# Centred rows and early small keys in the prologue, expert weights as float16 halves in the epilogue of a fused attention and expert kernel

### What is the reference?

```python
x = x + cross_attention(ln(x), ctx, ctx)     # 16 heads of 16, softmax over 12,544 keys; then Wo and bo
x = x + causal_linear_attention(ln(x))       # W1, b1; no softmax; W2, b2
h = ln(x); logits = h @ wg                   # 8 experts, top 1, at most C = 16 rows for each expert
xd[e] = the rows of h that go to expert e    # 16 x 256
eo[e] = relu(xd[e] @ w1[e]) @ w2[e]          # w1: 256 x 1024, w2: 1024 x 256, all float32
x = x + gate * eo gathered back              # gate: the softmax probability of the expert chosen
```

### Which lines change?

In the prologue the rows are only centred ahead of the turn, and 1/std is applied when the queries are evicted. The small keys for the first maximum come from the high halves alone, in a product of their own (`k_first_ps`), and the queries are made ahead of the last key products. In the stream every expert's w1, and the w2 of the first 4 experts, is loaded to a staging tile, and VectorE splits it there, times 64, into a high and a low float16 half (8 operations on 128x512 for each expert, over three chunks of a loop iteration or two chunks of the head and tail). In the epilogue the dispatched rows are split into halves too, which take the 32 columns of an expert as 16 high and 16 low; `pe_up` for both groups and `pe_down` for the first run as float16 products with both halves of the weights. The high and the low part of a hidden row come out as separate rows: they are turned, and then added by a reduction on VectorE, before the relu on ScalarE and, for the first group, another split on VectorE. The second group's w2 stays float32 and is loaded at the end, 4 MB in place of 8.

```diff
-        "slot": np.broadcast_to(np.where(np.arange(E * EW) % EW < C, np.arange(E * EW), -1), (P, E * EW)),
+        "slot": np.broadcast_to(np.arange(E * EW) // EW * EW + np.arange(E * EW) % C, (P, E * EW)),
...
-        m1_sb = sb("m1_sb", [P, E, KT, F])
+        m1_hi = sb("m1_hi", [P, E, 4, 512], FP16)
+        m1_lo = sb("m1_lo", [P, E, 4, 512], FP16)
+        m2_hi = sb("m2_hi", [P, EG, 4, 512], FP16)
+        m2_lo = sb("m2_lo", [P, EG, 4, 512], FP16)
...
+        stage = ssb("stage", [P, 4, 512])
+        w_f = stage[:, 0:2, :].rearrange("p e (n d) -> p (e n) d", d=D)
+        wk_f, wv_f = w_f[:, 0:KT, :], w_f[:, KT:2 * KT, :]
+        wv_grown = m1_hi[:, 0, 0:2, :].rearrange("p a b -> p (a b)").bitcast(F32).rearrange("p (e d) -> p e d", d=D)
+        q_first = stage[:, 2, :].bitcast(FP16).rearrange("p (j r s) -> p j r s", j=NPAIR, r=PR)
+        k_first = stage[:, 3, 0:32].bitcast(FP16).rearrange("p (e k) -> p e k", e=KT)
+        kst_first = stage[:, 3, 32:160].bitcast(FP16).rearrange("p (j k) -> p j k", j=NPAIR)
...
-        m2_sb = sb("m2_sb", [P, E, FT, D])
+        m2_sb = sb("m2_sb", [P, EG, FT, D])
...
-        xd_t = sb("xd_t", [P, KT, E * EW])
+        xd_t = sb("xd_t", [P, KT, E, 2, C], FP16)
+        hid_sum = sb("hid_sum", [P, NG, 2, 4 * EG, C])
...
-        hid_t = [sb(f"hid_t{g}", [P, FT, P]) for g in range(NG)]
+        hid_t = [sb("hid_t0", [P, FT, EG, 2, C], FP16), sb("hid_t1", [P, FT, EG, 2, C])]
...
-            sp.dma_start(m1_sb[:, e, :, :], m1[e]).then_inc(pro("m1"), 16)
+            sp.dma_start(stage[:, :, :], m1[e]).then_inc(pro("experts"), 16)
+
+        def down_load(sp, i):
+
+            sp.dma_start(stage[:, :, :], m2[i]).then_inc(pro("experts"), 16)
+
+        DOWN_AT = {3: 0, 6: 1, NCH - 8: 2, NCH - 5: 3}
...
+                if first and c.it is None and c.u in DOWN_AT:
+                    down_load(sp, DOWN_AT[c.u])
...
+            pe.wait_ge(pro("consts"), 16)
+            pe_turn(pe, pro, xn, pro("xn"))
             pe.wait_ge(fast("ctx_hi"), 1)
+            pe.wait_ge(pro("wk_hi"), 1)
+            for e in range(KT):
+                product(0, wk_hi, ctx_hi, e)
+            pe.wait_ge(pro("wk_lo"), 1)
+            for e in range(KT):
+                product(0, wk_lo, ctx_hi, e)
+            pe.wait_ge(pro("wk_hi"), 2)
             for m in range(KT):
-                pe.wait_ge(pro("wk_hi"), m + 1)
                 for e in range(KT):
-                    product(m, wk_hi, ctx_hi, e)
-                pe.wait_ge(pro("wk_lo"), m + 1)
-                for e in range(KT):
-                    product(m, wk_lo, ctx_hi, e)
-                if m == 0:
-                    pe.wait_ge(pro("consts"), 16)
-                    pe_turn(pe, pro, xn, pro("xn"))
+                    mm = nc.tensor.matmul(v_ps[:, m * FIRST:(m + 1) * FIRST], wk_hi[:, e, m * P:(m + 1) * P],
+                                          ctx_hi[0][:, e, 0:FIRST], start=(e == 0), stop=(e == KT - 1))
+            mm.then_inc(pro("k_first_ps"), 1)
+            for e in range(KT):
+                product(1, wk_hi, ctx_hi, e)
+            pe_queries(pe)
+            pe.wait_ge(pro("wk_lo"), 2)
+            for e in range(KT):
+                product(1, wk_lo, ctx_hi, e)
             pe.wait_ge(fast("ctx_lo"), 1)
             for m in range(KT):
                 for e in range(KT):
...
             if first:
                 pe.wait_ge(pro("cleared"), CLEARED)
                 pe_first_keys(pe)
...
-                pe_queries(pe)
                 pe.wait_ge(pro("q_first"), 1)
                 pe_turn_queries(pe, pro, q_first, q_tp_first)
+                pe_warm(2)
                 pe_keys(pe, s, c, 1, 0)
...
+                act.wait_ge(pro("k_first_ps"), 1)
+                nc.scalar.activation(k_first[:, :, :], v_ps[:, 0:KT * FIRST].rearrange("p (m k) -> p m k", m=KT),
+                                     ACT.Copy, scale=1.0 / GROWN).then_inc(pro("k_first"), 1)
+                act.wait_ge(pro("wv"), 16)
+                nc.scalar.activation(wv_hi[:, :, :], wv_f, ACT.Copy, scale=GROWN).then_inc(pro("wv_hi"), 1)
                 act_ctx_hi(act, s, c, 1)
-                act.wait_ge(s("keys"), 1)
-                nc.scalar.activation(k_first[:, :, :], k_ps3[:, :, 0:FIRST], ACT.Copy, scale=1.0 / GROWN)\
-                  .then_inc(pro("k_first"), 1)
                 act_keys(act, s, c, 0)
-                act.wait_ge(pro("wv_grown"), 1)
-                nc.scalar.activation(wv_hi[:, :, :], wv_f, ACT.Copy).then_inc(pro("wv_hi"), 1)
                 act_queries(act, pro, q_tp_first)
                 act.wait_ge(pro("q_first"), 1)
                 nc.scalar.activation(q_rep[:, :, :, 0:NSLOT:2], q_first[:, :, :, 0:1].to_broadcast([P, NPAIR, PR, 2]),
                                      ACT.Copy).then_inc(pro("q_rep"), 1)
+                act_ctx_hi(act, s, c, 2)
                 act_keys(act, s, c, 1)
-                act_ctx_hi(act, s, c, 2)
             else:
                 act_ctx_hi(act, s, c, 0)
                 act_keys(act, s, c, 0)
...
+                dve.wait_ge(pro("moments"), 1)
+                nc.vector.tensor_scalar(xn[:, :], x_sb[:, :], moments[:, 0:1], None, ALU.subtract).then_inc(pro("xn"), 1)
                 dve.wait_ge(pro("consts"), 16)
                 nc.vector.tensor_copy(ident_q[:, :], ident)
                 dve_key_weights(dve, 0)
-                dve_normed(dve, pro, x_sb)
                 dve_key_weights(dve, 1)
                 dve.wait_ge(pro("cleared"), CLEARED)
+                dve.wait_ge(pro("rstd"), 1)
                 dve.wait_ge(pro("q_ps"), 1)
-                nc.vector.tensor_copy(q_first[:, :, :, 0], q_ps).then_inc(pro("q_first"), 1)
+                nc.vector.tensor_scalar(q_first[:, :, :, 0], q_ps, rstd[:, 0:1], None, ALU.mult).then_inc(pro("q_first"), 1)
+                dve.wait_ge(pro("q_first"), 1)
+                nc.vector.scalar_tensor_tensor(out=q_rep[:, :, :, 1], in0=q_ps, scalar=rstd[:, 0:1],
+                                               in1=q_first[:, :, :, 0], op0=ALU.mult, op1=ALU.subtract)\
+                  .then_inc(pro("q_rep"), 1)
+                dve_queries(dve, pro, q_tp_first)
                 dve_keys(dve, s, c, 0)
-                dve_queries(dve, pro, q_tp_first)
-                dve.wait_ge(pro("q_first"), 1)
-                nc.vector.tensor_tensor(q_rep[:, :, :, 1], q_ps, q_first[:, :, :, 0], ALU.subtract)\
-                  .then_inc(pro("q_rep"), 1)
                 dve_first_max(dve)
                 dve.wait_ge(s("heads_max"), 1)
                 dve_row_max(dve, s, chunk_max)
...
+        def dve_split(dve, hi, lo, quarters, last, n):
+
+            for a in quarters:
+                nc.vector.tensor_scalar(hi[:, a, :], stage[:, a, :], GROWN, None, ALU.mult).then_inc(pro("expert_hi"), 1)
+            dve.wait_ge(pro("expert_hi"), 4 * n + quarters[-1] + 1)
+            for a in quarters:
+                op = nc.vector.scalar_tensor_tensor(out=lo[:, a, :], in0=stage[:, a, :], scalar=GROWN, in1=hi[:, a, :],
+                                                    op0=ALU.mult, op1=ALU.subtract)
+            if last:
+                op.then_inc(pro("split"), 1)
+
+        def dve_experts(dve, c):
+
+            if c.it is None:
+                for at_chunk, i in DOWN_AT.items():
+                    n = i if i < 2 else E + i
+                    if c.u == at_chunk + 1:
+                        dve.wait_ge(pro("experts"), 16 * (n + 1))
+                        dve_split(dve, m2_hi[:, i], m2_lo[:, i], (0, 1), False, n)
+                    if c.u == at_chunk + 2:
+                        dve_split(dve, m2_hi[:, i], m2_lo[:, i], (2, 3), True, n)
+            elif c.u >= 2:
+                e = c.it - HEAD // RING
+                if c.u == 2:
+                    dve.wait_ge(pro("experts"), 16 * (c.it - HEAD // RING + 3))
+                quarters = {2: (0, 1), 3: (2,), 4: (3,)}[c.u]
+                dve_split(dve, m1_hi[:, e], m1_lo[:, e], quarters, c.u == RING, c.it - HEAD // RING + 2)
         def dve_centring(dve, n):
...
             dve.wait_ge(s("stats"), 1)
...
-            for e in range(E):
-                sp.dma_start(m2_sb[:, e, :, :], m2[e]).then_inc(epi(f"m2_{e // EG}"), 16)
+            for i in range(EG):
+                sp.dma_start(m2_sb[:, i, :, :], m2[EG + i]).then_inc(epi("m2_1"), 16)
...
+            nc.gpsimd.memset(hid_t[1][:, :, :, 1, :], 0.0).then_inc(epi("v_bd_zero"), 1)
...
-                act.wait_ge(epi("xd_ps"), 1)
-                nc.scalar.activation(xd_t[:, 0, :], s_ps[0][:, 0:E * EW], ACT.Copy).then_inc(epi("xd_t_a"), 1)
+                for e in range(KT):
+                    act.wait_ge(epi("xd_ps"), e + 1)
+                    nc.scalar.activation(xd_t[:, e, :, 0, :], xd_rows(e)[:, :, 0, :], ACT.Copy, scale=ROWS_DOWN)\
+                      .then_inc(epi("xd_hi"), 1)
...
-                    nc.scalar.activation(hid[g][:, 0:F // 2], s_ps[g][:, 0:F // 2], ACT.Relu)\
```

(167 more changed lines are left out.)

### What did one profiled run look like?

The page is one execution under the profiler, slowest core; times in us unless marked ns, Lnnn a source line. Parts: engine busy times, 40 slices in busy tenths (PEclk is TensorE's granted clock), DMA queues, the critical chain, the costliest instruction groups (busy, mean ns, idle before and its releaser), DMA issues.

```text
span 336.6 us, 14580 instructions
## 1 busy us (share of the span) xinstructions
PE 324.9 (97%) x6275; PEld 260.2 (77%) x6278; DVE 95.0 (28%) x191; ACT 251.0 (75%) x318; POOL 65.5 (19%) x72
## 2 busy tenths in 40 slices
PE   6899999999999999999999999999999999989995
PEld 2678888888888888888888888888888888766352
DVE  7423343422112131313131313121222212054521
ACT  4588888888788889888888888888888887811120
POOL 7422121212121121212121212121212120020000
PEclk9799999999999999999999999999999999999999
DMA  6357733337455373373554642824643422039910
GB/s 191 99 176 244 200 101 113 116 123 234 134 178 179 109 238 120 109 249 107 148 199 138 212 146 80 274 82 140 218 131 104 130 78 95 4 100 423 424 59 19
DMA packets 35701, 52.42 MB, mean 156 GB/s; under 512 B 6740, under 2 KB 26964, under 8 KB 33620
## 3 DMA queue, kind: packets, MB, share of 16 engines
q1 hardware_dynamic: 35380, 51.76, 46.2%
q10 hardware_dynamic: 288, 0.20, 0.2%
HBM read 32.52 MB, written 0.13 MB: 97 GB/s over the span
## 4 chain that ended last, share of the span: by engine, by line
PE 92%; DVE 3%; ACT 1%; DMA 1%; issue 1%; ACTq 0%; DVEq 0%
PE o_ps L483 27%; PE k_ps L431 20%; PE v_ps L447 19%; PE s_ps L468 16%; PE s_ps L1278 2%; DMA c_sb<-in_consts 1%; ACT weights_f L646 1%; PE k_ps L1297 1%; PE v_ps L1297 1%; DVE wk_lo L734 1%; PE s_ps L540 1%; PE k_ps L514 0%; PE s_ps L1227 0%; DVE attn L1079 0%; PE o_ps L1195 0%
## 5 line engine op out<-in xcount | busy, mean ns | idle before, releaser
L646 ACT ACTIVATE weights_f<-s_ps 128x1024 f32<-128x1024 f32 x196 | 189.9, 1021 | 41.0 <-PE s_ps L468 40.4
L392 POOL TENSOR_TENSOR ctx_lo<-ctx_f,ctx_hi 128x512 f16<-128x512 f32 x49 | 56.6, 1156 | 211.4 <-ACT ctx_hi L622 211.4
L483 PE MATMUL o_ps<-weights_f,v_st 128*17 128x128 f32 x3136 | 96.1, 273 | 0.2 <-ACT weights_f L646 0.2
L695 DVE SCALAR_TENSOR_TENSOR k_lo<-k_ps,k_hi 128x512 f16<-128x512 f32 x49 | 33.9, 692 | 198.7 <-ACT k_hi L628 198.7
L483 PEld LDWEIGHTS o_ps<-weights_f,v_st 128*17 128x17 f32 x3136 | 81.2, 97 | 6.1 <-ACT weights_f L646 0.5
L468 PE MATMUL s_ps<-q_st,kst 64*128 64x128 f16 x1568 | 61.5, 217 | 0.5 <-ACT weights_f L646 0.4
L468 PEld LDWEIGHTS s_ps<-q_st,kst 64*128 64x128 f16 x1568 | 44.0, 94 | 21.9 <-issue 17.7
L447 PE MATMUL v_ps<-wv_hi,ctx_hi 128*128 128x256 f16 x196 | 37.4, 273 | 0.0
L447 PE MATMUL v_ps<-wv_hi,ctx_lo 128*128 128x256 f16 x196 | 37.4, 273 | 0.0
L447 PE MATMUL v_ps<-wv_lo,ctx_hi 128*128 128x256 f16 x196 | 37.4, 273 | 0.0
L431 PE MATMUL k_ps<-ctx_hi,wk_hi 128*128 128x256 f16 x192 | 37.1, 275 | 0.0
(11 more groups left out here) (191 smaller groups left out, 131.8 us busy)
## 6 DMA issues: line engine op xcount, KB each, us to landing
m_sb<-in_m SPq DMA_DIRECT2D x16, 1024.0 KB, 6.9
ctx_f<-in_ctx_t SPq DMA_DIRECT2D x49, 256.0 KB, 2.8
kst<-k_hi SPq DMA_DIRECT2D x98, 128.0 KB, 2.1
kst<-k_lo SPq DMA_DIRECT2D x49, 128.0 KB, 2.1
w_sb<-in_w SPq DMA_DIRECT2D x1, 768.0 KB
m_sb<-in_wk SPq DMA_DIRECT2D x1, 256.0 KB, 3.2
wq_sb<-in_wq SPq DMA_DIRECT2D x2, 128.0 KB, 4.4
m_sb<-in_wv SPq DMA_DIRECT2D x1, 256.0 KB, 4.6
```

The costliest lines, as they stand in the source:

```text
L392: nc.gpsimd.tensor_tensor(ctx_lo[b][:, :, :], ctx_f[c.parity(k)][:, :, :], ctx_hi[b][:, :, :], ALU.subtract).then_inc(s("ctx_lo"), 1)
L483: mm = nc.tensor.matmul(o_ps[half][PR * j:PR * j + VC, col:col + T], v_st[b][:, t, half * HH + h, :], weights_of(c, i)[:, w:w + T], start= ...
L646: nc.scalar.activation(weights_of(c, i)[:, :], s_ps[i % 2][:, :], ACT.Exp).then_inc(s("weights"), 1)
L695: nc.vector.scalar_tensor_tensor(out=k_lo[b][:, :, :], in0=k_ps3, scalar=1.0 / GROWN, in1=k_hi[b][:, :, :], op0=ALU.mult, op1=ALU.subtract ...
```

### How long did it take before?

| | |
|---|---|
| time, median of 3 runs | 335.99 us (335.69 to 340.49) |
| time of the profiled execution | 338.41 us |
| span of the profile | 336.6 us |
| TensorE busy (share of the span) | 324.9 us (97%) |
| ScalarE busy | 251.0 us (75%) |
| VectorE busy | 95.0 us (28%) |
| GpSimd busy | 65.5 us (19%) |
| mean granted TensorE clock | 0.995 |
| TensorE busy from 16 to 300 us | 281.87 of 284 us |
| TensorE busy from 0 to 16 us | 11.82 of 16 us, granted clock 0.89 |
| load of 1 MB of an expert, issue to landing, median | 6.9 us |
| TensorE on the chain of waits | 92% of the span |

### What was expected?

The prediction took the serial epilogue and the prologue to decide, with TensorE busy 281.87 of 284 us between them. It summed 336.0 - 4.8 (epilogue) - 0.5 (prologue) = 330.7 us, range 329.0 to 333.5 us.

### What happened to the run time?

The edit saved 1.5% of the run time.

The changed kernel took 332.18 us (median of 6 runs, 331.24 to 333.86), the kernel before 336.83 us in the 6 runs beside it: a ratio of 0.9853, with a 95% interval of 0.9816 to 0.9891. That is 1.5% less time, within the 2% line. In a second set it took 333.08 us against 337.53 us, ratio 0.9863 (0.9814 to 0.9912).

What follows compares the result with a forecast made beforehand.

Steps and rivals of the forecast that it cites:

- Products at half the time, 5.4 us less: Epilogue: float16 128x512 and 128x256 moving passes take half the float32 time despite twice the products, removing 3.6 + 1.8 us.
- About 0.6 us of new waiting: Epilogue: TensorE waits some 0.3 us beside the shrunken up product and 0.3 us before the first turn.
- Prologue 0.5 us less: Prologue: q_first comes about 1.5 us earlier, but k_lo moves behind the query evictions; 0.5 us remains at first scores.
- The stream takes the splits without loss: Stream: at most 4 operations of about 0.65 us per chunk fit VectorE's 4.4 us wait; TensorE should not notice.
- The rival: Stream: late staging loads delay VectorE, holding TensorE up about 0.8 us in each of 12 loads, 340 us; no separate chance.
- The sum: Whole kernel: 336.0 less 4.8 (epilogue) and 0.5 (prologue) gives 330.7 us, 1.6% less.

### Why was the prediction right, and where a step of it missed?

The forecast was 330.7 us within 329.0 to 333.5 us, 1.6% less than before; 332.18 us and a ratio of 0.9853 were measured. The main cause of the shorter time is the epilogue, whose expert products run as float16 halves. From the operation that fixes the rows' places (`disp`) to VectorE's last one (`res`) it takes 15.60 us in place of 19.95, 4.35 us less. With the old prologue put back into the changed kernel this stretch was 15.61 us and the kernel took 332.03 us, against 337.87 us for the kernel before beside it; a second set of that kernel gave 333.27 us against 337.53 us. With the new prologue alone the stretch stayed at 19.97 us and the kernel took 336.07 us against 337.87 us.

- **Products at half the time, 5.4 us less: right in kind, a little too large.** Up and first down products took 7.27 + 3.59 = 10.86 us on the chain. As float16 they take 1.05 + 1.84 + 1.06 + 0.99 us on the chain, and the last quarter of the up products, about 0.9 us, runs beside the additions; that is 5.8 us, so 5.0 us less. The four-matmul groups do start four times as often as in float32 (0.22 us against 0.89).
- **About 0.6 us of new waiting: mostly right.** The prediction put 0.3 us ahead of the first turn and 0.3 us ahead of the first down product. The first turn followed the up product after 0.03 us, since VectorE's operations on the routing ended in time. Ahead of the down product TensorE stood still for 0.30 us. What was left out of the sum is that the dispatched rows are split by ScalarE and then VectorE: from `disp` to the first up product 2.01 us in place of 1.87. The float32 down products of the second group came out at 3.56 in place of 3.45 us. Net 4.35 us, where 4.8 had been forecast.
- **Prologue 0.5 us less: the step that missed.** The query eviction was forecast 1.5 us earlier than 11.80 us; it came at 7.86 us, and first scores 2.72 us earlier. The 11.80 us were read as the normal course of the prologue, but in that execution TensorE's granted clock was 0.50 from 9 to 12 us (the mean of 0.89 over the first 16 us, in the table before, pointed to it). With the old prologue and the clock at 1.00, the eviction came at 10.11 us and first scores at 15.50 us. At equal clock, then, the new order brings the eviction 2.25 us earlier, where 1.5 us had been forecast, and the split that makes the low key halves (k_lo), which now lies behind the query evictions, gives 1.2 us of it back, where 1.0 us had been: the path was right, and the gain ahead of it was sized too small. So of the 2.72 us between the two profiles 1.03 us belong to the order of the work and 1.69 us to that execution: the last key products and the query products took 1.39 + 1.72 us on the chain at the half clock against 0.83 + 0.88 us, 1.4 us more, and they began 0.3 us later. In the time of a run the order is known less well: among the runs with a mean clock of 0.996 or more it is 0.85 us with the new prologue alone (335.73 against 336.58 us) and 0.5 us in the changed kernel (332.49 against 333.0 us). Over all runs it is 1.8 us in the first case and 0.2 us in the second.
- **The stream takes the splits without loss: right.** From first scores to the last eviction it took 277.38 us with the splits and 277.39 us without them, both with the new prologue. The operations were costed at 0.65 us each; the low half took a median of 0.692 us, the high half only 0.420 us. The Trainium skill, "VectorE: DVE Perf Modes", The perf-mode tier table, gives `tensor_scalar` on float32 in SBUF twice the rate and `tensor_tensor`, which reads two tensors, the single one; the trace goes the same way, 0.420 us for the `tensor_scalar` of the high half against 0.692 us for the low half, whose operation reads two tensors too. The rival was that VectorE waits for late staged loads and thereby holds TensorE up by 0.8 us a load, 340 us in all. Its first half came: VectorE waited 11.0 us for them, at most 3.3 us at a time. Its second half didn't, since the slack of 4.4 us a chunk took the waits. The 6.9 us to landing that it was built on were a median over all 16 expert loads of the kernel before: the 8 in the stream took 5.4 us and the 8 at the end, one behind the other, 11.8 us. The 12 staged loads landed after 5.0 us.
- **The sum.** In the profiles 0.5 us too much in the epilogue and 0.5 us too little in the prologue nearly cancel, which is luck. The time itself came out 1.5 us over the forecast. Of this 0.8 us are the starting point: the forecast began at 336.0 us, the median of three runs, and the kernel before had 336.83 us in the six runs beside the changed one (337.5 and 337.9 us in later sets). The other 0.65 us are the gain, 4.65 us between the medians where 5.3 us had been forecast; with runs that spread over 2.6 and 4.8 us it can't be put down to one term.

What stays open is why runs with a high mean clock still spread from 331.2 to 333.4 us. One source was seen: at the start of the stream TensorE waited for the low key halves to land, 1.4 us with fillers in the old prologue, 0.3 us in another run with the old prologue and 0.6 us in one with the new prologue; in the five other profiles there was no such wait. In which stretch the clock fell was seen in one execution only; of the others just the mean is known.

### What carries over to other kernels?

Float32 products on small weights that are known early can be split into float16 halves in the slack of a stream that another engine bounds; what it brings is read from the chain at the end, and what it costs from the idle time of the splitting engine in each chunk (4.4 us a chunk here, of which the splits took up to 2.2 us). Halving products on a chain of turn, eviction and product moves the limit to the evictions: with half of the float16 matmuls of the expert products left out as well, the stretch from `disp` to `res` fell by only 0.76 us more, where their time on the chain would have given 2.5. Before a stretch is costed from its rows, its granted clock should be looked at, and whether the profiled execution was near the median.

### What did the runs show that was not expected?

The half clock in the prologue comes and goes with the run. In the profile before, TensorE was busy from 1.3 to 5.3 us and idle from 6.3 to 7.4 us, and the mean granted clock was 0.85 from 8 to 9 us and 0.50 from 9 to 12 us, that is 1.2 of 2.4 GHz; four query matmuls took 1.92 us there and 1.03 us at full clock. With nearly the same idle stretch (TensorE busy 1.77 us from 5 to 8 us, against 1.30 us in the profile before) another execution kept 1.00. The Trainium skill, "TensorE: Matmul & The Clock Gate", Part 1, says the gate follows how busy TensorE has been; the counts go the same way. A mean clock under 0.996 was seen in 23 of 52 runs with the old prologue, in 4 of 22 with the new one, and in 1 of 10 with seven matmuls of zeros in the gaps of the old one. The new prologue keeps TensorE busy 13.63 of the first 16 us; the old one 11.82 us in the profile before and 12.24 us in the one at full clock. In one set of 19 runs of the kernel before, the 9 under that clock took 2.9 us more than the others (medians of 339.46 and 336.58 us), which is more than the 1.4 us that the half clock cost in the profiled one. The profiled one had a mean clock of 0.995 and those nine 0.982 to 0.994, so they lost more clock than it did; where in the run isn't known. The bound of 0.996 was drawn once the runs were seen; with 0.995 the counts are 19 of 52, 4 of 22 and 1 of 10, so that the tie between the prologue and the clock is likely and not shown.
